# The attention stages of a vision tower: one loop staggered over token groups, one stage's product list rewritten

## The chip, the cores and the metric

The program runs on 1 core of a Trainium2 chip. A core has TensorE (PE, matrix products into the accumulation memory PSUM), VectorE (DVE), ScalarE (ACT), GpSimd (POOL) and SyncE (SP, which here issues most DMAs). Each engine works through its own instruction list in order, and the lists wait for each other by semaphores. The metric is the device time of the whole program in microseconds, lower is better.

## The reference

64 images of 96 x 96 go through a patch embedding to 36 tokens of 192 channels each (2304 tokens), and then through four layers of different kinds: attention, a feed-forward layer, a state-space scan, mixtures of experts. Two parts bear on this change. The first is a causal linear attention with a decay, within each image:

```python
q = (elu(x @ Wq) + 1) * 64**-0.5 ; k = elu(x @ Wk) + 1 ; v = x @ Wv
log_f_cum = clip(cumsum(log(clip(sigmoid(x @ Wf + bf), 1e-6))), -20, 20)
# q is scaled by exp(log_f_cum), k by exp(-log_f_cum); causal sums over tokens
h = numerator / (denominator + 1e-6) ; return (layernorm(h) * gamma + beta) @ Wo
```

The second gives full attention to the 5 tokens of an image with the lowest score, and a mean-mixing to the other 31:

```python
scores = sigmoid(n @ Wr + br) ; idx = top_k(-scores, 5)
attn_out = softmax(q @ k.T / 4) @ v @ Wo + bo                 # 12 heads of 16
pooled = sum_l scores / (sum(scores) + 1e-6) * n
mix_out = (n + scores * pooled) @ Wm + bm
merged = where(in idx, attn_out, mix_out)
```

## The kernel before

The program is a row of blocks, each with a list for every engine and a barrier at its end; activations stay in SBUF as [96 channels, 2, 2304 tokens]. All products are float32. A block's SP list also loads the next block's weights and zeroes some tables in memory. The blocks before and after the two of this change are layer norms and an output projection.

`decay_attention_block` (lines 527 to 679) takes the tokens in 8 groups of 288 (8 images). PSUM has 8 banks, four for each of two groups (`ps(j, q)`, j = 0 or 1). A loop of four passes does two groups a pass, step by step: PE makes q/k products and forget products (line 565) and values (571) of both groups; ACT and DVE make the gates (605 to 642), a running sum of logs (648) and its exponentials, and q and k (657, 659); PE makes the scores of both (579); DVE masks them (664); PE makes a row of sums with a matrix of ones and the weighted values (587, 591); DVE adds 1e-6 (670), takes a reciprocal (673) and multiplies twice (676). Nothing of the next pass is issued by PE until `S["out"]` of the group is there. POOL copies the group's tokens for the value products (553).

`mix_attention_block` (682 to 1217) is written out without a loop. PE's list is one sequence of steps: `scores`, `token_rows` (9 pairs of transposes, line 796, evicted by ACT and stored to memory so that the chosen tokens can be gathered), `values` (16 steps, 809), `picked` (transposes of the gathered tokens, 828), `keys(g)` (8 groups, 819), `queries` (837), and for each of 4 batches of 16 images `logits` (852), `turn` (transposes of the softmax, 865), `context` (880), `turn_context` (896), `attended` (904). `merged(g)`, for 8 groups, makes the mixing products (921), then adds the attended rows at the chosen places (926), in banks 6 and 7 for every g. DVE weighs and pools tokens (1112 to 1121), finds the chosen ones (1094 to 1108), makes the mixing input (1127, 1130), the selection (1142), the maximum and normalization of each batch's softmax (`top`, `normalize`), the zeroing of chosen tokens in the mixing input (`keep`, 1134) and the last addition (`add`, 1179). POOL issues the gather (759) and spreads the queries over heads (770). SP loads the mask (`kept`) as soon as it is stored. The order of these steps in each list is the order in which they are called at the end of the list's function.

Of the kernel before, what the change touches and what calls it, by code (L numbers as in the profile page):

```python
# [29 lines left out]
P = 96  # L30
# [496 lines left out]
def decay_attention_block(nc, m, w, load, x, dst):  # L527
# [13 lines left out]
    r4 = lambda a, k: a.rearrange("p (a b) -> p a b", a=k)  # L541
    with nc.Block() as block:
# [12 lines left out]
        @block.tensor  # L555
        def _(pe):
            pe.sem_inc(S["values"], 2)
            pe.wait_ge(m.loaded, m.due)
            with pe.Fori(0, GROUPS // 2) as i:
                for j in range(2):  # L560
                    g = 2 * i + j
                    pe.wait_ge(S["out"], g + 1)
                    for q, wt in enumerate((w["Wqk"], w["Wff"])):
                        for c in range(2):
                            last = nc.tensor.matmul(ps(j, q)[:, 0:N], wt[:, c, :], x[:, c, span(g, N)],
                                                    start=c == 0, stop=c == 1)
                    last.then_inc(S["products"], 1)
                    pe.wait_ge(S["copied"], g + 1)
                    for p in range(4):
                        for c in range(2):  # L570
                            last = nc.tensor.matmul(ps(j, 2 + p // 2)[0:PAIR, (p % 2) * D:(p % 2) * D + D],
                                                    s[f"x{j}"][:, c, p * PAIR:p * PAIR + PAIR], w["Wv"][:, c, :],
                                                    start=c == 0, stop=c == 1)
                    last.then_inc(S["values"], 1)
                for j in range(2):
                    g = 2 * i + j
                    pe.wait_ge(S["qk"], g + 1)
                    for p in range(4):
                        last = nc.tensor.matmul(ps(j, 0)[0:PAIR, p * PAIR:p * PAIR + PAIR],
                                                s[f"k{j}"][:, p * PAIR:p * PAIR + PAIR],  # L580
                                                s[f"q{j}"][:, p * PAIR:p * PAIR + PAIR], start=True, stop=True)
                    last.then_inc(S["scores"], 1)
                for j in range(2):
                    g = 2 * i + j
                    pe.wait_ge(S["masked"], g + 1)
                    pe.wait_ge(S["v_copied"], g + 1)
                    nc.tensor.matmul(ps(j, 3)[0:P, 0:N], m.ones[0:PAIR, 0:P],
                                     s[f"score{j}"].rearrange("p a b -> p (a b)"), start=True, stop=True)
                    for c in range(2):
                        for p in range(4):  # L590
                            last = nc.tensor.matmul(ps(j, 1 + c)[0:P, p * PAIR:p * PAIR + PAIR],
                                                    s[f"v{j}"][:, p, c * P:c * P + P], s[f"score{j}"][:, p, :],
                                                    start=True, stop=True)
                    last.then_inc(S["sums"], 1)

        @block.scalar
        def _(act):
            nc.scalar.preload_act_table_set(LOG_EXP)
            act.wait_ge(S["negb"], 1)
            with act.Fori(0, GROUPS // 2) as i:  # L600
                for j in range(2):
                    g = 2 * i + j
                    act.wait_ge(S["products"], g + 1)
# [78 lines left out]
def mix_attention_block(nc, m, w, load, x, x0, mix, work, score, kept, rows, bom, dram_score, dram_mask, dram_code):  # L682
# [36 lines left out]
    with nc.Block() as block:  # L719
# [57 lines left out]
        def _(pe):  # L777
# [22 lines left out]
            def values():  # L800
                for b in range(BATCHES):
                    for p in range(0, GB, 2):
                        u = (GB * b + p) // 2
                        if u >= 2:
                            pe.wait_ge(S["v_out"], u - 1)
# [130 lines left out]
            for g in range(1, 5):  # L936
                keys(g)
# [2815 lines left out]
```

## Time and profile before

| | us |
|---|---|
| median of 3 runs | 2731.86 |
| lowest and highest | 2727.55 to 2739.22 |
| the profiled execution | 2728.09 |
| its span, first to last instruction | 2726.3 |
| PE busy in the span | 2216.0 (81%) |
| DVE busy | 1295.8 (48%) |
| ACT busy | 1074.7 (39%) |
| POOL busy | 944.8 (35%) |
| mean granted PE clock | 0.887 |

The profiled execution's own time is what the parts of the stages add up to, and it lies 3.8 us under the median. PE's busy share is that of a pipelined engine: it is not a share of its peak. The granted clock of PE has two levels, 0.50 (1.2 GHz) and 1.00 (2.4 GHz). Times in rows count from the start of the span. A float32 product stands as two records in the trace (four products of line 565 are "x8").

### The profile page before, as it was taken

The page shows a single profiled execution, that of the slowest core. Times are in us where ns is not written, and L with a number is a line of the kernel's source. Part 1 is how long each engine was busy: PE and PEld are TensorE (multiplying, and loading weights), DVE is VectorE, ACT ScalarE, POOL GpSimd, SP SyncE. Part 2 cuts the span into 40 slices and gives each one's busy share as a digit, 9 for nine tenths or more (in the row PEclk, how much of TensorE's full clock was granted, in tenths as well). Part 3 has the DMA queues.
Part 4 walks back from the last instruction along what each step waited for, and adds up shares of the span by engine and source line. Part 5 has one row for each costly group of instructions (what it writes and reads, how often), then busy time and mean ns, then how long its engine had stood idle before and what let it go on. Part 6 is the DMA issues. An engine that isn't in the chain of part 4 may idle for free. (4 is left out here: it accounts for less than half of the span.)

```text
span 2726.3 us, 39098 instructions
## 1 busy us (share of the span) xinstructions
PE 2216.0 (81%) x10708; PEld 1468.3 (54%) x10708; DVE 1295.8 (48%) x2165; ACT 1074.7 (39%) x2327; POOL 944.8 (35%) x826
## 2 busy tenths in 40 slices
PE   7886897979998789897857777762999969993995
PEld 5663554434554557444423333341878747883884
DVE  2555612047886223216679999941111126773111
ACT  0325314256665222425666666541323224220332
POOL 0000301005662100000068888823434331554665
PEclk9778858978999889998879999965999979996997
DMA  4001201010000310100000000002555541001675
GB/s 139 19 16 34 63 1 58 13 49 1 0 0 1 96 51 0 36 4 10 5 1 0 0 0 0 0 26 68 177 159 170 149 110 45 9 10 37 173 180 139
DMA packets 88723, 139.66 MB, mean 51 GB/s; under 512 B 32749, under 2 KB 67431, under 8 KB 85324
## 3 DMA queue, kind: packets, MB, share of 16 engines
q1 hardware_dynamic: 67688, 121.05, 13.7%
q0 software_dynamic: 20960, 17.72, 4.2%
q8 instruction: 34, 0.56, 0.1%
q14 instruction: 41, 0.34, 0.1%
HBM read 113.07 MB, written 23.89 MB: 50 GB/s over the span
## 5 line engine op out<-in xcount | busy, mean ns | idle before, releaser
L3373 DVE TENSOR_TENSOR scratch<-scratch,psum 128x512 f32<-128x512 f32 (+1 forms) x116 | 73.9, 637 | 483.3 <-ACT scratch L3351 483.3
L2369 POOL TENSOR_TENSOR scratch<-scratch 128x864 f32<-128x864 f32 x128 | 257.5, 2014 | 30.8 <-DVE scratch L2423 27.9
L2423 DVE TENSOR_TENSOR_SCAN scratch<-psum,scratch 128x864 f32<-128x864 f32 x128 | 250.4, 1956 | 22.0 <-POOL scratch L2349 5.1
L1481 POOL TENSOR_TENSOR scratch<-full,scratch 128x576 f32<-128x576 f32 x96 | 134.8, 1405 | 267.2 <-ACT scratch L1437 244.0
L2322 ACT ACTIVATE psum<-full,rates 128x280 f32 (+1 forms) x384 | 170.4, 486 | 113.9 <-DVE scratch L2423 113.9
L3299 PE MATMUL psum<-scratch,full 128*128 128x256 f32 (+1 forms) x928 | 212.3, 372 | 0.0
L2248 PE MATMUL psum<-scratch,identity 128*128 128x512 f32 (+1 forms) x512 | 208.5, 532 | 0.0
L3299 PEld LDWEIGHTS psum<-scratch,full 128*128 128x128 f32 (+1 forms) x928 | 162.0, 188 | 39.2 <-issue 27.6
L3218 POOL DMA_INDIRECT scratch<-rows,scratch x108 | 103.6, 959 | 212.0 <-PE psum L3281 185.3
L3351 ACT ACTIVATE scratch<-psum 128x512 f32<-128x512 f32 (+1 forms) x116 | 64.6, 557 | 245.8 <-PE psum L3303 245.8
L3314 PE MATMUL psum<-full,scratch 128*128 128x192 f32 (+1 forms) x928 | 154.6, 326 | 0.0
L3236 POOL DMA_INDIRECT sums<-scratch x92 | 139.0, 1511 | 42.7 <-issue 20.1
L1527 DVE TENSOR_TENSOR_SCAN scratch<-psum,scratch 128x288 f32<-128x288 f32 x192 | 134.8, 744 | 35.4 <-ACT psum L1453 27.7
L3314 PEld LDWEIGHTS psum<-full,scratch 128*128 128x128 f32 (+1 forms) x928 | 149.7, 180 | 0.0
L2504 POOL DMA_INDIRECT pairs<-full x108 | 107.6, 997 | 113.9 <-DVE full L2721 83.7
L2548 PE MATMUL psum<-full,weights 96*116 (+1 forms) x576 | 127.4, 382 | 0.0
L2248 PEld LDWEIGHTS psum<-scratch,identity 128*128 128x128 f32 x512 | 89.5, 190 | 67.1 <-issue 61.9
L3303 PE MATMUL psum<-scratch,full 64*128 64x256 f32 (+1 forms) x928 | 121.7, 381 | 0.0
L2362 POOL TENSOR_TENSOR scratch<-full 128x864 f32 (+1 forms) x8 | 16.3, 2034 | 295.4 <-DVEq L2387 295.4
L232 PE MATMUL psum<-scratch,mean_weights 96*96 96x288 f32 x352 | 98.7, 438 | 22.4 <-ACT scratch L249 22.4
L2548 PEld LDWEIGHTS psum<-full,weights 96*116 96x116 f32 x576 | 104.8, 182 | 21.3
L2412 DVE TENSOR_TENSOR scratch<-scratch,psum 128x864 f32<-128x864 f32 (+1 forms) x128 | 112.8, 882 | 6.3 <-ACT scratch L2309 6.3
(492 smaller groups left out, 4317.6 us busy)
## 6 DMA issues: line engine op xcount, KB each, us to landing
full<-a_w SPq DMA_DIRECT2D x24, 1152.0 KB, 5.0
full<-f_Wgu SPq DMA_DIRECT2D x22, 696.0 KB, 5.4
full<-a_w SPq DMA_DIRECT2D x24, 576.0 KB
full<-f_W SPq DMA_DIRECT2D x16, 576.0 KB, 4.0
full<-f_Wdown SPq DMA_DIRECT2D x22, 348.0 KB
sums<-zeros SPq DMA_DIRECT2D x24, 288.0 KB
scratch<-patches SPq DMA_DIRECT2D x8, 864.0 KB, 4.6
full<-sums SPq DMA_DIRECT2D x24, 288.0 KB, 5.9
```

Of the source, the lines that this page charges most:

```text
L1481: nc.gpsimd.tensor_tensor(s[f"b{p % 2}"], delta[:, part(p):part(p) + 1, span(i, N)].broadcast_to([128, 2, N]), s[f"bc{p % AHEAD}"], ALU.mu ...
L1527: nc.vector.tensor_tensor_scan(s[f"h{p % 2}"][:, e, :], a[e], s[f"b{p % 2}"][:, e, :], 0.0, ALU.mult, ALU.add).then_inc(S["scan"], 1)
L2248: last = nc.tensor.matmul(acc[:, lo:hi], m.identity[:], s[f"y{q % YS}"][:, lo:hi], start=False, stop=q == STATES - 1)
L2322: last = nc.scalar.activation(bl(a[q % 2][:, c * N:c * N + N])[:, :, 1:L], bl(dt[:, c, span(i, N)])[:, :, 1:L], ACT.Exp, scale=rates[:, c, ...
L2369: nc.gpsimd.tensor_tensor(s[f"b{q % 2}"], s["dtx"], s[f"bc{q % 2}"].broadcast_to([128, C, N]), ALU.mult).then_inc(S["b"], 1)
L2412: nc.vector.tensor_tensor(by_chunk(s[f"y{q % YS}"])[:, 0:own, :], s[f"h{q % 2}"][:, 0:own, :], m.psum[:, 7:8, 0:N].broadcast_to([128, own, ...
L2423: nc.vector.tensor_tensor_scan(flat(s[f"h{q % 2}"]), a[q % 2], flat(s[f"b{q % 2}"]), 0.0, ALU.mult, ALU.add).then_inc(S["scan"], 1)
L2548: last = nc.tensor.matmul(up(n)[:, b, q * TWO:q * TWO + TWO], each[:, c, k * chunk:k * chunk + chunk], x[:, c, span(i, TWO)], start=c == 0 ...
L3236: nc.gpsimd.indirect_dma_start(out=sums[j], in_=s[f"y{j}"][:, h, :], in_offset=None, compute_op=ALU.add, out_offset=bass.IndirectOffsetOnA ...
L3299: nc.tensor.matmul(out(q, a), wt[:, q, cols(a)], x[:, 0, :], start=a == 0, stop=False)
L3303: last = nc.tensor.matmul(out(q, a), wt[half, 2, cols(a)], x[half, 1, :], start=False, stop=a == 1)
L3314: last = nc.tensor.matmul(m.psum[0:HALF, 6 + j, h * D:h * D + D], s[f"hidden{j}"][:, k, h * HALF:h * HALF + HALF], wb[f"wd{j}"][:, k, :], ...
```

## The change

In the decaying attention the loop is staggered by one group. Products and values of group 0 stand ahead of it; each step then issues the products of group g+1, the scores of g, the values of g+1 and the sums of g; the last group's scores and sums stand behind it. A loop of three passes holds two such steps, and a seventh stands alone. The weighted values go to banks 2 and 3 instead of 1 and 2 (the last 72 columns to the free end of bank 3), so that bank 1 is free for the next products. The inverse of the row sums is taken by ACT, as exp(-ln(x + 1e-6)), instead of DVE's add and reciprocal, and the division is done in three pieces.

In the merged stage the key products come first, two of them between the token rows, each waiting for its own half's eviction alone; the value products go to banks 6 and 7 and stand between logits, turns and contexts, and each batch's context waits only for its own values. `merged` is split into `mixing` (the products with Wm) and `place` (the attended rows), odd groups in banks 0 and 1. DVE's list moves `top(0)` ahead of the selection, does the pooling and the `keep` one half of the channels at a time, and brings `top(2)`, `top(3)` and `normalize(3)` forward. The pooling uses the tile of the mask as its buffer, so SP loads the mask last and behind `S["pooled"]`.

On PE, one pass of the loop of the decaying attention; before, from the second group's products to the end of the pass (565 products, 571 values, 579 scores of both groups, 587 and 591 sums):

```order
L565 MATMUL psum<-full,weights 128x288 x3
L571 MATMUL psum<-weights,scratch 72x192 x8
L579 MATMUL psum<-scratch 72x72 x8
L587 MATMUL psum<-scratch,ones 96x288
L591 MATMUL psum<-scratch 96x72 x8
L587 MATMUL psum<-scratch,ones 96x288
L591 MATMUL psum<-scratch 96x72 x8
```

After, one step of the loop (578 products and 587 values of group g+1, 595 scores and 603, 607 sums of group g):

```order
L578 MATMUL psum<-full,weights 128x288 x3
L595 MATMUL psum<-scratch 72x72 x4
L583 REGISTER_ALU
L587 MATMUL psum<-weights,scratch 72x192 x8
L603 MATMUL psum<-scratch,ones 96x288
L607 MATMUL psum<-scratch 96x72 x8
```

The scores now have the next group's products ahead of them, and the sums its values.

On PE, the first half of the merged stage; before (785 scores, 796 token rows, 809 values, 828 picked, 819 keys, 837 queries, 852 logits, 865 turn):

```order
L785 MATMUL psum<-full,weights 96x384 x12
L796 MATMUL psum<-identity,full 128x96 x36
L809 MATMUL psum<-weights,full 36x192 x128
L828 MATMUL psum<-identity,full 96x64 x10
L819 MATMUL psum<-full,weights 96x288 x4
L837 MATMUL psum<-scratch,weights 96x320 x4
L819 MATMUL psum<-full,weights 96x288 x16
L852 MATMUL psum<-full,scratch 32x36 x32
L819 MATMUL psum<-full,weights 96x288 x4
L852 MATMUL psum<-full,scratch 32x36 x32
L865 MATMUL psum<-identity,scratch 100x128 x4
```

After, from the same start (838 scores, 849 token rows, 873 keys, 863 values, 882 picked, 891 queries, 906 logits):

```order
L838 MATMUL psum<-full,weights 96x384 x12
L849 MATMUL psum<-identity,full 128x96 x16
L873 MATMUL psum<-full,weights 96x288 x4
L849 MATMUL psum<-identity,full 128x96 x12
L873 MATMUL psum<-full,weights 96x288 x4
L849 MATMUL psum<-identity,full 128x96 x8
L873 MATMUL psum<-full,weights 96x288 x24
L863 MATMUL psum<-weights,full 36x192 x32
L882 MATMUL psum<-identity,full 96x64 x10
L891 MATMUL psum<-scratch,weights 96x320 x4
L863 MATMUL psum<-weights,full 36x192 x32
L906 MATMUL psum<-full,scratch 32x36 x32
```

All keys stand ahead of the values, four of the 16 value steps ahead of the picked tokens and the rest behind the queries.

On PE, one batch in the tail of the merged stage; before (896 turn_context, 921 mixing, 926 placing, 865 turn, 904 attended, 880 context):

```order
L896 MATMUL psum<-weights,scratch 96x20 x8
L921 MATMUL psum<-full,weights 96x288 x4
L926 MATMUL psum<-full,scratch 96x288 x2
L865 MATMUL psum<-identity,weights 100x128 x4
L904 MATMUL psum<-weights,coef 40x192 x4
L880 MATMUL psum<-scratch,weights 32x96 x32
L921 MATMUL psum<-full,weights 96x288 x4
L926 MATMUL psum<-full,scratch 96x288 x2
```

After (947 turn_context, 970 mixing, 982 placing, 933 context, 919 turn, 955 attended):

```order
L947 MATMUL psum<-weights,scratch 96x20 x8
L982 MATMUL psum<-full,scratch 96x288 x4
L933 MATMUL psum<-scratch,weights 32x96 x32
L919 MATMUL psum<-identity,weights 100x128 x4
L955 MATMUL psum<-weights,coef 40x192 x4
L970 MATMUL psum<-full,weights 96x288 x4
L947 MATMUL psum<-weights,scratch 96x20 x8
L970 MATMUL psum<-full,weights 96x288 x4
```

The placings of two groups now stand together, each some steps behind its mixing product.

The diff, cut to its core:

```diff
+    def summed(j, c, p):
+        bank, at = (3, N) if c and p == 3 else (2, c * N + p * PAIR)
+        return ps(j, bank)[0:P, at:at + PAIR]
+
+    def staggered(engine, first, both, last):
+        first(0, 0)
+        with engine.Fori(0, GROUPS // 2 - 1) as i:
+            both(2 * i, 0)
+            both(2 * i + 1, 1)
+        both(GROUPS - 2, 0)
+        last(GROUPS - 1, 1)
...
-                    pe.wait_ge(S["out"], g + 1)
-                    for q, wt in enumerate((w["Wqk"], w["Wff"])):
+            def values(g, j):
+                pe.wait_ge(S["copied"], g + 1)
+                pe.wait_ge(S["out"], g + 1)
...
+            def both(g, j):
+                products(g + 1, 1 - j)
+                scores(g, j)
+                values(g + 1, 1 - j)
+                sums(g, j)
...
+            def inverse(g, j):
+                act.wait_ge(S["sums"], g + 1)
+                nc.scalar.activation(s[f"den{j}"], ps(j, 3)[0:P, 0:N], ACT.Ln, bias=m.eps[0:P, 1:2]).then_inc(S["den"], 1)
+                act.wait_ge(S["den"], g + 1)
+                nc.scalar.activation(s[f"den{j}"], s[f"den{j}"], ACT.Exp, scale=-1.0).then_inc(S["recip"], 1)
+
+            def both(g, j):
+                step(g + 1, 1 - j)
+                inverse(g, j)
...
-                    nc.vector.tensor_scalar(s[f"den{j}"], ps(j, 3)[0:P, 0:N], 1e-6, None,
-                                            ALU.add).then_inc(S["den"], 1)
-                    nc.vector.reciprocal(s[f"den{j}"], s[f"den{j}"]).then_inc(S["recip"], 1)
+            def divide(g, j):
+                dve.wait_ge(S["recip"], g + 1)
+                first, rest = 3 * PAIR, g * N + 3 * PAIR
+                nc.vector.tensor_tensor(dst[:, 0, span(g, N)], ps(j, 2)[0:P, 0:N], s[f"den{j}"], ALU.mult)
+                nc.vector.tensor_tensor(dst[:, 1, bass.ds(g * N, first)], ps(j, 2)[0:P, N:N + first],
+                                        s[f"den{j}"][:, 0:first], ALU.mult)
+                nc.vector.tensor_tensor(dst[:, 1, bass.ds(rest, PAIR)], ps(j, 3)[0:P, N:N + PAIR],
+                                        s[f"den{j}"][:, first:N], ALU.mult).then_inc(S["out"], 1)
+
+            def both(g, j):
+                gates(g + 1, 1 - j)
+                mask(g, j)
+                decays(g + 1, 1 - j)
+                scaled(g + 1, 1 - j)
+                divide(g, j)
...
+    wide = lambda g: 0 if g % 2 else WIDE_BANK
...
-            sp.dma_start(kept, dram_mask[1:2, :].broadcast_to([P, T])).then_inc(S["kept_loaded"], 16)
+            sp.wait_ge(S["pooled"], 1)
+            sp.dma_start(kept, dram_mask[1:2, :].broadcast_to([P, T])).then_inc(S["kept_loaded"], 16)
...
+            def mixing(g):
+                if g >= 2:
+                    pe.wait_ge(S["out"], g - 1)
+                elif g:
+                    pe.wait_ge(S["sub"], BATCHES)
+                else:
+                    pe.wait_ge(S["v_out"], BATCHES * GB // 2)
+                    pe.wait_ge(S["mixed"], 2)
+                for c in range(2):
+                    for k in range(2):
+                        nc.tensor.matmul(m.psum[0:P, wide(g) + c, 0:N], w["Wm"][:, k, c * P:c * P + P],
+                                         mix[:, k, span(g, N)], start=k == 0, stop=False)
+
+            def place(g):
...
+                for c in range(2):
+                    step(nc.vector.tensor_tensor(kept, x[:, c, :], mix[:, 0, :], ALU.mult))
+                    last = nc.vector.tensor_reduce(s["pooled"][:, c, :], bl(kept), AXX, ALU.add)
```

## Rows read from the trace of the kernel before

Columns of the windows view: the stretch and its length, busy us of PE, PE's weight loads, DVE, ACT and POOL with the number of instructions, the granted PE clock, DMA's share and GB/s. Columns of a timeline: start, us, engine, line, operation, output<-input, shape, how many in a row, and in brackets the idle time before it and what ended that.

**Rows 1.** Windows view, the two stages: busy per engine, clock, DMA.
```profile
84.30:190.90 106.60, 85.73 (x400) 69.80 (x400) 54.23 (x96) 22.05 (x49) 5.06 (x8) 0.69 0.02 8
272.50:425.30 152.80, 137.08 (x1118) 84.45 (x1118) 61.98 (x61) 35.62 (x76) 25.87 (x13) 0.69 0.10 29
```

**Rows 2.** Timeline, decaying attention, PE and the last DVE result.
```profile
110.80 4.20 PE L565 MATMUL psum<-full,weights 96*128 x8
...
117.58 2.10 PE L565 MATMUL psum<-full,weights 96*128 x8
...
119.52 2.76 PE L571 MATMUL psum<-weights,scratch 96*72 96x192 f32 x16
...
126.54 2.19 PE L579 MATMUL psum<-scratch 64*72 64x72 f32 x16 [4.26 <-DVE scratch L659]
...
128.66 1.27 PE L587 MATMUL psum<-scratch,ones 72*96 72x288 f32 x2
...
132.24 1.21 PE L587 MATMUL psum<-scratch,ones 72*96 72x288 f32 x2
...
132.97 1.95 DVE L673 RECIPROCAL scratch<-scratch 96x288 f32<-96x288 f32 x1
...
189.97 0.82 DVE L676 TENSOR_TENSOR full<-psum,scratch 96x288 f32 x2 [0.16 <-DVE scratch L673]
```

**Rows 3.** Windows view, three stretches at one clock level each.
```profile
91.50:97.00 5.50, 5.50 (x31) 4.35 (x28) 1.22 (x3) 1.79 (x4) 0.67 (x1) 1.00 0.00 0
101.50:110.80 9.30, 9.21 (x52) 8.02 (x51) 4.85 (x9) 0.00 (x0) 0.00 (x0) 0.50 0.00 0
337.25:412.00 74.75, 69.63 (x572) 43.40 (x572) 15.07 (x28) 9.12 (x25) 3.96 (x3) 0.50 0.00 1
```

**Rows 4.** Timeline, merged stage: one shape at both clock levels.
```profile
283.52 0.82 PE L796 MATMUL psum<-identity,full 96*128 96x96 f32 x8
...
289.73 2.38 PE L796 MATMUL psum<-identity,full 96*128 96x96 f32 x12 [2.94 <-ACT scratch L986]
```

**Rows 5.** Timeline, first half of the merged stage.
```profile
289.19 1.00 ACT L986 ACTIVATE scratch<-psum 128x384 f32<-128x384 f32 x2 [3.00 <-DMA token_rows<-scratch]
...
292.04 22.95 PE L809 MATMUL psum<-weights,full 96*36 96x192 f32 x256
...
309.91 0.91 POOL L759 DMA_INDIRECT full<-token_rows,scratch  x1 [0.30 <-issue]
...
315.14 4.95 DVE L1130 TENSOR_TENSOR full<-full 96x4608 f32<-96x4608 f32 x1
...
319.64 6.39 POOL L770 TENSOR_TENSOR scratch<-coef,weights 96x480 f32<-96x480 f32 x4 [8.82 <-ACT coef L1012]
...
325.53 2.18 PE L819 MATMUL psum<-full,weights 96*96 96x288 f32 x8 [0.59 <-ACT full L999]
...
330.41 0.77 PE L852 MATMUL psum<-full,scratch 96*32 96x36 f32 x64
...
331.26 9.95 POOL L770 TENSOR_TENSOR scratch<-coef,weights 96x480 f32<-96x480 f32 x4 [5.23 <-PE psum L852]
...
338.86 1.09 PE L865 MATMUL psum<-identity,scratch 128*100 128x128 f32 x4 [4.87 <-DVE scratch L1165]
```

**Rows 6.** DMA view: issue to landing of the gather.
```profile
full<-token_rows,scratch POOLq DMA_INDIRECT x5, 3.6
```

**Rows 7.** Timeline, PE in the tail of the merged stage.
```profile
364.23 2.75 PE L896 MATMUL psum<-weights,scratch 128*96 128x20 f32 x16
...
366.81 4.13 PE L921 MATMUL psum<-full,weights 96*96 96x288 f32 x8
...
370.87 2.23 PE L926 MATMUL psum<-full,scratch 42*96 42x288 f32 x4
...
376.42 1.51 PE L904 MATMUL psum<-weights,coef 96*40 96x192 f32 x8 [1.17 <-ACT coef L1035]
...
377.86 1.53 PE L880 MATMUL psum<-scratch,weights 36*32 36x96 f32 x64
```

More of the change, by code:

```diff
@@ L596, in _, with first, last @@
+            def first(g, j):
+                products(g, j)
+                values(g, j)
+            def both(g, j):
[3 more added lines that the diff above has]
+                sums(g, j)
+            def last(g, j):
+                scores(g, j)
+                sums(g, j)
+            staggered(pe, first, both, last)
         @block.scalar
@@ new lines, in inverse @@
+            def inverse(g, j):
[6 more added lines that the diff above has]
+                inverse(g, j)
+            staggered(act, step, both, inverse)
@@ L679, in decay_attention_block, with first, last, mix_attention_block @@
+            def first(g, j):
+                gates(g, j)
+                decays(g, j)
+                scaled(g, j)
+            def both(g, j):
[4 more added lines that the diff above has]
+                divide(g, j)
+            def last(g, j):
+                mask(g, j)
+                divide(g, j)
+            staggered(dve, first, both, last)
     finish(nc, sems)
-def mix_attention_block(nc, m, w, load, x, x0, mix, work, score, kept, rows, bom, dram_score, dram_mask, dram_code):
+def mix_attention_block(nc, m, w, load, x, x0, mix, keys_out, score, kept, rows, bom, dram_score, dram_mask, dram_code):
@@ L787, in scores, with token_rows @@
                     last.then_inc(S["product"], 1)
-            def token_rows():
-                for u in range(RT // 2):
+            def token_rows(first, end):
+                for u in range(first, end):
                     if u >= 2:
@@ L918, in merged @@
                     pe.wait_ge(S["bom"], 64)
-                for c in range(2):
-                    for k in range(2):
-                        nc.tensor.matmul(m.psum[0:P, WIDE_BANK + c, 0:N], w["Wm"][:, k, c * P:c * P + P],
-                                         mix[:, k, span(g, N)], start=k == 0, stop=False)
                 pe.wait_ge(S["attended_out"], b + 1)
@@ L987, in token_rows, with values @@
                                          ACT.Copy).then_inc(S["rows"], 1)
-            def values():
-                for u in range(BATCHES * GB // 2):
+            def values(first, end):
+                for u in range(first, end):
                     act.wait_ge(S["v"], u + 1)
@@ L1048, in _ @@
             scores()
[L1049 to L1050 removed]
+            token_rows(0, 4)
+            keys(0)
+            token_rows(4, 7)
+            keys(1)
+            token_rows(7, RT // 2)
+            for g in range(2, GROUPS):
+                keys(g)
+            values(0, 4)
             picked()
[L1052 to L1053 removed]
             act.wait_ge(S["bq"], 1)
```

332 lines of the change are left out of this document (153 added, 179 removed).

## The prediction

> **What bounds the kernel now.** I read the windows view first. The change touches two stages, and they are 106.6 us and 152.8 us of the span of 2726.3 us [rows 1]. In both PE is the busiest engine (85.7 of 106.6, 137.1 of 152.8), DMA is nearly idle, and the granted clock averages 0.69, between the two levels 0.50 (1.2 GHz) and 1.00 (2.4 GHz). So a stage can gain in two ways: PE idles less, and what it does runs at the high level. Nothing outside the two stages is edited.
>
> Second, the timeline of one pass of the decaying attention (two groups of 288 tokens, four passes, 26.6 us each by [rows 1]). The reader is to see three things in [rows 2]. PE issues products and values of both groups, then waits 4.26 us for DVE's q and k. The same eight records of products take 4.20 us at the start of a pass and 2.10 us a few us later (1.94 from their start to the values' start, 117.58 to 119.52): that is the clock. And a DVE reciprocal of 1.95 us stands per group between the sums and the next pass, though DVE has 54 us of work in 106. [Rows 3] give the clock: 1.00 while PE goes on without a break, 0.50 through the scores and sums that follow the wait.
>
> Third, the merged stage [rows 5]: token rows held up 3.00 us by a DMA, values next, then seven key products that each wait for an eviction (0.59 us here), then a wait of 4.87 us for the first normalized softmax. After that wait the clock is 0.50 for the 74.75 us to 412, although PE is busy for 69.6 of them [rows 3]. There the order of PE's list is the end of the stage, at half speed.
>
> **Part 1: the decaying attention staggered.** Per group the change takes from DVE a small add and the reciprocal (1.95), puts a Ln and an Exp on ACT (an estimate of 0.5 each: ACT's 49 instructions of the stage take 22.05 us [rows 1]), and divides in three pieces where there were two (0.82 a pair; a third of 72 columns, at most 0.41 more). It adds no matmul. PE runs products of group g+1, scores of g, values of g+1, sums of g.
>
> PE's work for one group, at the high level: products 1.94 and values 2.60 (2.76 less the overlap with the next) [rows 2]. Scores and sums are only shown at 0.50: scores 2.19/2 = 1.10, and ones product plus sums 132.24 - 128.66 = 3.58. Small matmuls do follow the clock elsewhere: the 96-column transposes take 0.82/8 = 0.10 ahead of a wait of PE of 2.94 us and 2.38/12 = 0.20 behind it, a ratio of two as between the levels [rows 4]. Halved they are 0.55 and 1.8, so a group is 6.9 us; unhalved 9.2. I take 7.1, near the halved end, because of those rows.
>
> Does anything longer than 7.1 close the loop? For group g+1, DVE and ACT go from products to q and k in under 6.9 us for two groups together (119.68 to 126.54 [rows 2]), so one group's chain lies beside the values and sums and is ready about when the next products end. The other chain: sums of g, Ln and Exp (1.0), division (1.2), then DVE's first instruction for g+2. That is 2.2 us against next products of 1.94: a delay of some 0.3 us on DVE, which has over 2 us to spare ahead of the mask. The values of g+2 wait for that division as well, but stand behind the scores, 0.5 us later. So PE sets the period. What is late next if a term grows: the division, which would hold the values.
>
> Sum. The first 10 us are unchanged (low clock, as at the start now). By my count the first sums end 15.0 us into the stage; six more groups of 7.1 make 57.6; the last group pays its scores, mask behind a division, sums, inverse and division alone, 6.8. That is 64.4 us against 106.6: -42. I take -41 for the branches of a longer loop body. Bounds: with 9.2 a group, -25; with the whole loop at 0.50 (products 4.0, values twice 2.6, scores 1.1, sums 3.6 = 13.9 a group) 111 + 4 = 115, +9.
>
> **Part 2: the merged stage.** The matmuls are the same. Keys 0 and 1 fill the gap of the token rows, keys 2 to 7 follow and no longer wait for the other half's eviction, and values go between the softmaxes; mixing products are issued ahead of the attended rows that they are added to, odd groups in banks 0 and 1.
>
> First half, on before's time axis. Scores end at 283.5; nine pairs of token rows (0.41 each) and two keys (2.1 each) with about 1.5 of waits end at 293; six keys at 2.1 end at 305.6; with an eviction of 0.5 and four value steps (22.95/16 = 1.4 each) PE is at 312. The picked tokens can't come sooner: their last gather is issued until 310.8 and lands 3.6 later, 314.4 [rows 5, 6]. The load of the mask is moved behind SP's other loads and behind the pooling, and may share the DMA engines with that gather; nothing stands behind it on SP's queue, and its reader comes over 10 us later. Picked, copy and queries: 4.1, and 0.5 to evict: 319.0. Then POOL spreads the queries, 6.39/4 = 1.6 each when alone; beside a large two-input DVE instruction four took 9.95 [rows 5]. DVE's last such (ending 320.1 now, 0.5 later because the pooling is in four pieces) holds it, so the first logits go at 320.6 + 3.2 = 323.8, while PE does four value steps. From there PE has four logits (0.77 each [rows 5]), eight value steps, two turns and a context at half their low-clock times: 16.5, to 340.5, and an eviction: 341. The wait of over 2 us before the picked tokens is like the one of 2.94 after which the transposes run at 0.50 [rows 4]; I add 2 us of low clock: mixing starts at 343. That wait, and not the key evictions, is what is late there now.
>
> Tail. From there PE has 8 mixing products (4.06 at 0.50), 8 placings (2.2), 4 context turns (2.58), 4 attended (1.44), 3 contexts (1.5), 2 turns (1.1) [rows 5, 7]: 72.9 us at 0.50. At 1.00 a mixing is 2.18, as the key products of the same shape [rows 5], the rest about half: 40 with small waits. No wait in the list is longer than the filler ahead of it, by the same durations. Which level? These are the same small products as now, with waits of PE already short in before's tail, and the clock stayed at 0.50 for 75 us. So I take the tail low but for its beginning (some 11 us of low-clock work, still fast) and part of the last two mixings, which stand back to back: 72.9 - 5.3 - 3 = 64.6. End 343 + 64.6 + 1 (last addition) = 408.5 against 425.3: **-17**. Bounds: all high -41, all low from the start -8.
>
> **Sum.** -41 - 17 = -58 on the profiled 2728.1: 2670. The median shown is 3.8 above that run: **2674 us**.
>
> **Rivals.**
> A. The tail keeps the high clock (fillers leave it no break): -41 -41 = -82, 2650. For it: nothing in the new list waits long. Against it: 75 us at 0.50 with PE 93% busy. 17%.
> B. The loop takes 9 to 10 us a group, since small products don't speed up or the division holds the values: -25 -17, 2690. For it: the division chain is only just covered. 17%.
> C. The clock goes back and forth in the staggered loop: half of its groups at 13.9 instead of 7.1 cost 4 x 6.8 = 27, so -14 -17, 2701. For it: PE passes from one group's banks to the next four times in a period, and each pass hangs on a semaphore. Against it: a pass of before loses the clock only at its wait of 4.26 us [rows 2, 3]. 10%. The Trainium skill (TensorE: Matmul & The Clock Gate, section "A second HAM failure mode: psum-queue depth-cycling") tells of such a kernel: cycling through PSUM banks each iteration leaves PE many short idles between its groups of matmuls, and its clock moves between the levels. By that rule C would be the result; no row of before shows it.
> D. Slower. Short waits between the groups keep the clock at 0.50 through both stages: +9 in the loop; in the merged stage keys, values and the other products of the first half at twice the time (about 94 us from 284, to 378), and the tail 72.9: 452 against 425, +26. Total +35, 2767. It decides once the loop never rises. Against it: before rises in each of its four passes. 3%.
> E. The waits only move: ACT, now holding Ln and Exp of the inverse between two groups, delays both and the stages keep their length. 3%, 2725 to 2740.
> My forecast holds 50%, with 2658 to 2686 as its own range.
>
> **How the numbers follow.** The range 2643 to 2706 takes in the forecast, A, B and C with what their terms may miss on the inner side, and leaves out D, E and the outer parts of A and C, about 15%. 0.5% is 13.7 us, about what a measurement tells from no change: faster 0.94, same 0.03, slower 0.03.
>
> **What would show it.** In the profile after: the decay stage at 63 to 68 us with a clock near 0.9, no RECIPROCAL in it, PE idle almost only at its ends; scores at about half their 2.19 for two. In the merged stage keys without waits for ACT, PE waiting about 2 us for the gather, the normalize wait of 4.87 gone, and the tail at 0.50 over most of its length, mixing at 4.1. If scores and sums stand at 1.1 and 3.6 with the clock at 1.00, the halving was wrong; if ACT or DVE ends PE's waits in the loop, the period was; if the tail reads 1.00, the last term was.

## The result and the profile after

The changed kernel takes 2633.8 us (median of 4 runs, 2630.73 to 2642.58) against 2732.3 (4 runs, 2727.55 to 2739.22): a ratio of 0.9641, 95% interval 0.9614 to 0.9668, or -98.5 us. The forecast was 2674 with a range of 2643 to 2706: the sign was right, the forecast gain of 58 us too small. The profiled execution is the longest of the four, 2642.58 us with a span of 2640.8.

The two stages in the windows view (columns as in [rows 1], which they answer to), and under them the loop of the first and the second half of the other:

```profile
84.73:149.90 65.17, 61.33 (x400) 50.54 (x400) 36.69 (x89) 30.36 (x65) 6.03 (x8) 0.93 0.04 13
230.22:335.99 105.77, 98.31 (x1118) 64.17 (x1119) 61.17 (x64) 36.30 (x77) 23.82 (x14) 0.92 0.14 42
89.75:144.00 54.25, 52.66 (x367) 43.72 (x365) 33.60 (x81) 27.02 (x59) 4.76 (x6) 1.00 0.00 0
281.25:335.00 53.75, 51.31 (x874) 35.64 (x870) 25.02 (x36) 13.49 (x34) 7.68 (x6) 1.00 0.01 2
```

The instructions on PE are as many as before (400 and 1118); what changed is idle time and above all the clock, 0.93 and 0.92 where both had 0.69. Measured from PE's first product of a stage to its first product in the next block, the decaying attention went from 107.6 us (84.32 to 191.94) to 66.1 (84.73 to 150.80), the merged stage from 154.1 (272.52 to 426.60) to 105.8 (230.22 to 335.99): -41.5 and -48.3.

One period of the staggered loop, in the timeline; it answers to [rows 2]:

```profile
98.20 2.15 PE L578 MATMUL psum<-full,weights 96*128 x8
98.41 0.50 ACT L653 ACTIVATE scratch<-psum,eps 96x288 f32<-96x288 f32 x1 [0.96 <-PE psum L607]
98.94 0.44 ACT L655 ACTIVATE scratch<-scratch 96x288 f32<-96x288 f32 x1
100.20 0.22 DVE L710 TENSOR_TENSOR full<-psum,scratch 96x72 f32 x1
100.29 0.73 PE L595 MATMUL psum<-scratch 64*72 64x72 f32 x8
100.95 2.82 PE L587 MATMUL psum<-weights,scratch 96*72 96x192 f32 x16
103.61 0.65 PE L603 MATMUL psum<-scratch,ones 72*96 72x288 f32 x2
104.10 1.50 PE L607 MATMUL psum<-scratch 72*96 72x72 f32 x16
```

No PE row has a bracket: PE waits for nothing, and the next products start at 105.43, 7.23 us after these. The sums of the group before end at 98.36, its division at 100.42, 0.5 us ahead of the values that hang on it.

The merged stage on PE, from the six keys to the third mixing product; it answers to [rows 5, 7]:

```profile
249.64 12.10 PE L873 MATMUL psum<-full,weights 96*96 96x288 f32 x48
262.32 5.40 PE L863 MATMUL psum<-weights,full 96*36 96x192 f32 x64 [0.59 <-ACT full L1068]
268.95 0.73 PE L882 MATMUL psum<-identity,full 64*96 64x64 f32 x10 [1.22 <-DMA full<-token_rows,scratch]
270.64 4.55 PE L891 MATMUL psum<-scratch,weights 96*96 96x320 f32 x8 [0.96 <-ACT scratch L1075]
275.12 8.18 PE L863 MATMUL psum<-weights,full 96*36 96x192 f32 x64
...
299.67 2.18 PE L970 MATMUL psum<-full,weights 96*96 96x288 f32 x8 [0.59 <-ACT scratch L1062]
...
307.38 1.46 PE L947 MATMUL psum<-weights,scratch 128*96 128x20 f32 x16
308.77 1.22 PE L982 MATMUL psum<-full,scratch 42*96 42x288 f32 x8
...
312.20 2.18 PE L970 MATMUL psum<-full,weights 96*96 96x288 f32 x8
```

Two things are to be seen. The mixing product (970) takes 2.18 us where before's took 4.13 [rows 7]: the clock is 1.00 from 281 to the end of the stage. And the placings (982), now two in a row, take 1.22 us for eight records, where four records took 2.23: more than the clock's factor of two.

### The profile page after: what moved, and what is told of

It reads as the page before. It is cut to its first block and busy times, and to the rows that moved or that the text cites. A ratio compares the mean times of both kernels' runs of the same rounds, so it can differ in the third digit from the quotient of the medians.

```text
span 2640.8 us, 39110 instructions
## 1 busy us (share of the span) xinstructions
PE 2159.0 (82%) x10708; PEld 1431.7 (54%) x10708; DVE 1276.5 (48%) x2160; ACT 1085.0 (41%) x2343; POOL 943.1 (36%) x826
## 5 line engine op out<-in xcount | busy, mean ns | idle before, releaser
L2580 POOL DMA_INDIRECT pairs<-full x108 | 107.8, 998 | 114.3 <-DVE full L2797 84.1
L3379 PE MATMUL psum<-scratch,full 64*128 64x256 f32 (+1 forms) x928 | 122.2, 382 | 0.0
```

The lines of the kernel that those rows point to most:

```text
L3379: last = nc.tensor.matmul(out(q, a), wt[half, 2, cols(a)], x[half, 1, :], start=False, stop=a == 1)
```

## Experiments

The stage's length below is always that from PE's first product in it to PE's first product in the next block. Its tail is counted from the end of the last value product (line 863 of the changed kernel) to the same point; the new first half is what lies before. The changed kernel was profiled a second time as a measure for the others: its tail took 36.9 us in both profiles, its first half 68.9 in the first and 66.4 in the second. An edit of the tail is therefore judged by the tail.

| | time, us | ratio to before, 95% | merged stage, us | its new tail, us |
|---|---|---|---|---|
| before, in the same sessions | 2727.0 to 2730.1 | | 154.1 | |
| changed kernel again | 2631.9 | 0.9646 (0.9619 to 0.9673) | 103.3 | 36.9 |
| staggered attention alone | 2698.3 | 0.9880 (0.9854 to 0.9905) | 157.0 | |
| merged stage alone | 2680.6 | 0.9815 (0.9790 to 0.9840) | 103.3 | 36.9 |
| break ahead of the tail | 2648.6 | 0.9708 (0.9680 to 0.9736) | 112.2 | 43.3 |
| old tail | 2669.9 | 0.9784 (0.9755 to 0.9812) | 138.2 | 70.0 |
| before without its break | 2725.9 | 0.9990 (0.9975 to 1.0004) | 155.3 | |
| no fillers | 2671.2 | 0.9783 (0.9750 to 0.9816) | 142.4 | 73.5 |
| placings apart | 2653.0, one run | | 122.2 | 53.3 |
| paired, no fillers | 2639.4 | 0.9672 (0.9649 to 0.9695) | 115.6 | 47.4 |
| apart, with more products | 2643.3 | 0.9703 (0.9669 to 0.9736) | 114.3 | 46.2 |
| mixing bunched | 2636.7 | 0.9649 (0.9627 to 0.9672) | 105.9 | 37.7 |
| staggered, reciprocal on DVE | 2647.9 | 0.9707 (0.9685 to 0.9729) | 105.8 | 36.9 |
| logs, no stagger | 2720.0 | 0.9962 (0.9946 to 0.9977) | 154.1 | |
| no wait for the gather | 2627.7 | 0.9623 (0.9607 to 0.9639) | 101.2 | 36.9 |

### The parts alone, and the change again

> The kernel before with the staggered decaying attention alone; its merged stage is the old one. If the two stages gain independently of each other: -41.6 us, as the block starts of the two traces give for this stage (84.32 to 191.94 before, 84.73 to 150.80 after), so about 2690, stage near 65 us with the clock at 1.00 through the loop. Rival: the measured -98.5 holds some 8 us more than the two stages' -90 in the profiled executions, and they are this stage's: about 2682.

> The kernel before with the new merged stage alone. By the forecast's term (tail at 0.50) -17, about 2715. By the trace of the changed kernel (tail at 1.00 whatever the block ahead did) -48, about 2684, the stage near 104 to 106 us.

> The changed kernel once more. Time 2634 within 6 us. In the profiled execution shown so far the blocks behind the merged stage gave back 5 us against before (offset -90.6 at the end of the stage, -85.5 at the end of the program). If that is a variation from run to run of the later blocks, the offset at the end differs by some us in this profile while the two stages keep -41.6 and -48.3; if it follows from the change, it comes out at -85 again.

The edits are before with one of the two new functions, and the changed kernel as it is. The staggered attention took 66.2 us in its stage (84.15 to 150.36), as in the changed kernel, so the first theory holds for the stage; but its program gained only 32 us. Its profile is 41.6 us ahead at the end of the stage and 28.1 at the end of the program: unedited blocks gave back the rest, 3 us in the merged stage. The merged stage alone took 103.3 us, 50.8 less; the -17 of the forecast is out. The parts' medians sum to -81 and the whole to -98; most of these 17 us lie in blocks that no edit touches. One of these, where the same products come after the same wait, first in the first profile of the changed kernel, then in the second (timeline, PE):

```profile
476.12 5.48 PE L1322 MATMUL psum<-full,weights 96*128 x8 [3.39 <-DVEq L1366]
...
484.23 5.20 PE L1322 MATMUL psum<-full,weights 96*128 x8
```

```profile
473.66 4.54 PE L1322 MATMUL psum<-full,weights 96*128 x8 [3.39 <-DVEq L1366]
...
479.53 2.85 PE L1322 MATMUL psum<-full,weights 96*128 x8
```

The same code, the same wait of 3.39 us: once the second eight records still run at 0.50, once at 1.00, and PE's stretch in the block is 38.6 us or 30.8. That answers the third expectation: the offset at the end was -96.9 instead of -85.5, the stages the same within 2.5 us. It varies from run to run; a few us of a median are the later blocks' clock and not the edit.

The 2.5 us are in the first half of the merged stage, and again they are clock. In the second profile (timeline, PE):

```profile
272.66 4.06 PE L891 MATMUL psum<-scratch,weights 96*96 96x320 f32 x8 [0.96 <-ACT scratch L1075]
276.65 5.40 PE L863 MATMUL psum<-weights,full 96*36 96x192 f32 x64
```

In the first they took 4.55 and 8.18, behind waits of nearly the same size (1.40 for the gather here, 1.22 there; 0.96 for the copy in both).

### What sets the clock in the tail

The forecast missed here. Theory W was that waits between the old tail's steps hold the clock down; theory E that the break ahead of it does.

```diff
+                    pe.wait_ge(S["late"], 5)     # ahead of mixing(0), behind five extra spreadings on POOL
```

> The changed kernel with PE made to wait some 5.5 us right ahead of the first mixing product, for five spreadings of queries by GpSimd that nothing else needs: the place and size of the 4.87 us wait of the kernel before. Theory W (the waits inside the old tail held the clock down; a tail without waits lets it rise again): the clock falls at the break, rises within some 10 us as it did after the wait for the gather (270.6 to 280.85), so 5.5 + 5 = about +10 us against the changed kernel. Rival E (the break ahead of the tail put the clock down, and a tail of such short products doesn't raise it again): the tail stands at 0.50 to its end, 35 us become about 68, +33 and the break 5.5: about +38.

Timeline and windows of this run:

```profile
304.67 4.10 PE L981 MATMUL psum<-full,weights 96*96 96x288 f32 x8 [5.11 <-POOL scratch L832]
...
312.28 2.18 PE L981 MATMUL psum<-full,weights 96*96 96x288 f32 x8
```

```profile
302.00:308.50 6.50, 3.83 (x8) 2.35 (x9) 1.28 (x3) 0.01 (x1) 2.44 (x2) 0.50 0.01 3
308.75:342.50 33.75, 31.32 (x385) 21.41 (x383) 8.35 (x11) 5.95 (x18) 0.00 (x0) 1.00 0.01 1
```

The clock falls in the break, one mixing product runs at 0.50, then all is at 1.00 again: the tail grows by 6.4 us (36.9 to 43.3), not by 38. E is out: a break does not hold this tail down.

The old tail behind the new first half (and ScalarE's list to match). The placing now follows its mixing product for every group, and with one pair of banks each mixing product also waits for the last addition of the group before:

```diff
-    wide = lambda g: 0 if g % 2 else WIDE_BANK
+    wide = lambda g: WIDE_BANK
...
+            attended(0)
+            context(1)
+            merged(0)        # mixing(0), place(0)
+            turn_context(1)
+            merged(1)
+            turn(2)
```

> The changed kernel with the old order of the merged stage's tail behind its new first half: every mixing product stands right ahead of its own placing, all in one pair of banks, and PE waits for the addition of the group before and for the copies of the attended rows. Theory W (waits inside the tail hold the clock down): although the tail is entered at 1.00 without a break, the clock falls at its first waits and stays at 0.50 for most of it; tail about 70 us where it was 35, stage 135 to 142 against 105, time about 2666. Rival E (only the break ahead of the tail did it): the clock stays at 1.00; 35 + 4 for placings that stand alone + some 10 us of waits, tail about 50, stage 119, time about 2647.

The kernel before without the break ahead of its tail, in DVE's list:

```diff
             top(0)
-            keep()
             normalize(0)
+            keep()
```

> The kernel before with one swap in VectorE's list: the first normalization ahead of the zeroing of the chosen tokens, which takes away the wait of 4.87 us ahead of the old tail and nothing else. Theory W: the wait goes (-4 to -5), the old tail still falls to 0.50 by its own waits, stage 146 to 149 against 152, time about 2726. Rival E: without the break the old tail holds 1.00, stage about 115 to 120, time about 2695.

Windows of the old tail, then one row of the other run's timeline:

```profile
299.00:306.75 7.75, 7.12 (x110) 5.04 (x109) 3.48 (x7) 1.72 (x6) 0.00 (x0) 1.00 0.01 2
314.25:368.25 54.00, 50.21 (x258) 27.66 (x254) 6.44 (x8) 3.50 (x11) 0.00 (x0) 0.50 0.00 1
```

```profile
347.35 4.15 PE L819 MATMUL psum<-full,weights 96*96 96x288 f32 x8 [3.46 <-ACT full L999]
```

The old order, entered at 1.00 and without a break ahead of it, loses the clock by itself: it falls at 307, is back at 1.00 from 311 to 313.5, and then stands at 0.50 for 54 us. PE's waits in it are of 0.63, 1.17, 1.17 and 0.84 us. The stage is 138.2 us, W's number. In the other run the swap moved the break instead of removing it: PE waited 3.46 us for ACT three steps later, and from there to the end of the stage the clock is 0.50. That run does not tell W and E apart.

The changed kernel without fillers, its second banks kept (four batches alike):

```diff
-            mixing(0)
             turn_context(0)
             context(1)
             turn(2)
             attended(0)
-            mixing(1)
             turn_context(1)
-            place(0)
-            place(1)
+            merged(0)        # mixing(0), place(0)
+            merged(1)
```

> The changed kernel with its second pair of banks and its order, but each mixing product right ahead of its placing, so that nothing fills the times in which ScalarE copies the turned context and the attended rows: waits of PE of about 1 us, two to a batch. If waits of about 1 us are enough to hold the clock down: tail 60 to 70 us, stage 130 to 140, time about 2662. If not (it takes longer or denser ones): the waits alone, some 8 of 0.7 to 1.2, +6 to +8, stage about 112, time about 2640.

The changed kernel with its placings apart (in three batches):

```diff
             place(0)
-            place(1)
             context(2)
+            place(1)
             turn(3)
```

> The changed kernel with the two placings of a batch, which use the two halves of TensorE's rows (partitions 0 to 41 and 64 to 105), kept apart by another step in three of four batches; nothing else is moved. In the changed kernel a pair of them, eight records, takes 1.22 us. If neighbours on different row halves run beside each other: a single one takes about 1.1 at 1.00, +1 us a pair, stage +3. If a placing simply costs 0.61: stage +0.

Without fillers (timeline, windows), PE waits 0.85 us three times in all:

```profile
304.18 1.77 PE L947 MATMUL psum<-weights,scratch 128*96 128x20 f32 x16 [0.85 <-ACT scratch L1109]
...
309.85 2.23 PE L982 MATMUL psum<-full,scratch 42*96 42x288 f32 x4
```

```profile
297.00:305.00 8.00, 7.15 (x134) 5.52 (x131) 5.51 (x11) 3.11 (x8) 0.00 (x0) 1.00 0.01 2
305.50:371.00 65.50, 63.78 (x287) 34.63 (x287) 7.19 (x9) 4.15 (x13) 0.00 (x0) 0.50 0.00 1
```

That would fit W. The placings apart do not. This run, of which there is one execution, has no wait of PE in the tail behind the first 0.59:

```profile
308.77 1.21 PE L982 MATMUL psum<-full,scratch 42*96 42x288 f32 x4
...
310.83 1.58 PE L982 MATMUL psum<-full,scratch 42*96 42x288 f32 x4
...
314.80 4.16 PE L970 MATMUL psum<-full,weights 96*96 96x288 f32 x8
```

```profile
299.75:311.50 11.75, 11.75 (x195) 8.83 (x196) 3.26 (x6) 2.77 (x8) 0.00 (x0) 1.00 0.01 1
311.75:325.00 13.25, 13.25 (x46) 8.18 (x44) 1.62 (x2) 1.79 (x5) 0.00 (x0) 0.50 0.01 1
328.75:342.00 13.25, 13.25 (x44) 8.29 (x40) 2.20 (x3) 1.19 (x4) 0.00 (x0) 0.50 0.00 1
```

By the profile PE is busy 13.25 of 13.25 us and yet at 0.50. A single placing takes 1.21 us at 1.00, the pair 1.22: the two row halves do run beside each other, worth 1.1 us a pair. The Trainium skill (TensorE: Matmul & The Clock Gate, section "Part 3: Packing small matmuls — row/col tiling") tells of matmuls on different rows of the array that run concurrently; the 1.21 and 1.22 agree. But the tail grew by 16.4 us (36.9 to 53.3), not 3: keeping the pairs apart also lost the clock. So W fell as the whole cause, and theory P (the pairing keeps the clock) was set against it.

No fillers again, with the pairs (the edit is shown against the run without fillers, four batches alike):

```diff
             turn_context(1)
-            merged(0)
-            merged(1)
+            mixing(0)
+            mixing(1)
+            place(0)
+            place(1)
```

> As the run without fillers (mixing products of a batch only after the turned context, with waits of PE of 0.85 us a batch, clock at 0.50 from 305 to the end of the stage, tail 74 us), but with the two placings of a batch next to each other, as in the changed kernel. Theory W (the short waits lose the clock): it is lost again, stage 138 to 143. Theory P (neighbouring placings, which run beside each other on the two row halves, are what keeps the clock; alone they lose it, as the run with the placings apart did without any wait): the clock stays at 1.00, stage about 105 + 3 = 108, time about 2635 to 2640.

```profile
303.25:310.00 6.75, 6.75 (x20) 4.53 (x20) 0.00 (x0) 0.54 (x2) 0.00 (x0) 0.50 0.01 2
310.25:316.75 6.50, 5.65 (x103) 3.79 (x102) 2.28 (x3) 1.25 (x3) 0.00 (x0) 1.00 0.01 3
317.00:323.50 6.50, 6.50 (x15) 3.92 (x15) 0.00 (x0) 0.54 (x2) 0.00 (x0) 0.50 0.00 0
323.75:330.50 6.75, 5.90 (x104) 4.06 (x103) 2.28 (x3) 1.19 (x4) 0.00 (x0) 1.00 0.01 2
```

With the same waits and the pairs kept the clock falls after each wait but rises again: 115.6 us, nearer to P (108) than to W (138 to 143). The tail is 10.5 us longer than the changed kernel's by the waits with what they do to the clock; in the run without fillers it is 26.1 longer still. Between these two runs only the order of two steps differs, but it does two things: the placings stand alone, and the two mixing products no longer stand together. Is it pairing as such, or how much short work stands between full-size products?

The placings apart, with more products (the kernel's output is as before, since nothing reads the bank):

```diff
+            def dense(b):
+                pe.wait_ge(S["prob_out"], b)
+                for k in range(4):
+                    nc.tensor.matmul(m.psum[0:P, TURN, 0:N], w["Wm"][:, k % 2, 0:P], mix[:, k % 2, span(0, N)],
+                                     start=k % 2 == 0, stop=k % 2 == 1)
...
             place(0)
+            dense(3)
             context(2)
             place(1)
```

> The run with the placings apart, with four further products of the shape of the mixing products (96 rows, 96x288) behind the first placing of two of the batches, written to a bank that nothing reads; they are extra work of about 2.1 us each time at 1.00. With the placings apart and no wait of PE the clock fell at 311.6 and 328.7 and the stage was 122 us. If the mix of work decides: the clock holds 1.00, stage 103 to 105 + 3.5 (single placings) + 4.3 (extra products) = 111 to 113. If pairing as such decides: it falls as before, stage 122 + 4 or more.

The changed kernel with its mixing products bunched (and two of DVE's steps exchanged to match):

```diff
             turn_context(1)
-            place(0)
-            place(1)
             context(2)
             turn(3)
             attended(1)
-            mixing(2)
+            place(0)
+            place(1)
             turn_context(2)
+            mixing(2)
             mixing(3)
```

> The changed kernel with the pairs of placings kept, but the third to sixth mixing products issued two at a time, so that six short steps (turned contexts, context, softmax transposes, attended, pair of placings, turned contexts: 6.6 us at 1.00) stand between mixing products where four or five (4.8 us) did; by the durations of the trace PE waits for nothing. If pairing as such decides: the clock holds, stage 103 to 106, time as the changed kernel. If the mix of work decides: it falls in one or more of these stretches, and each costs 3 to 7 us as in the run with paired placings and waits: stage 108 to 120.

Windows, first the run with more products, then the bunched one:

```profile
299.25:331.25 32.00, 31.99 (x365) 21.88 (x366) 7.34 (x12) 5.74 (x17) 0.00 (x0) 1.00 0.01 2
331.50:334.75 3.25, 3.25 (x8) 1.61 (x6) 0.43 (x1) 0.00 (x0) 0.00 (x0) 0.50 0.00 0
335.00:342.00 7.00, 7.00 (x36) 3.96 (x34) 0.75 (x1) 0.65 (x2) 0.00 (x0) 1.00 0.00 0
```

```profile
299.25:333.60 34.35, 33.42 (x392) 22.93 (x392) 8.74 (x14) 6.44 (x20) 0.00 (x0) 1.00 0.01 1
```

Four more full-size products (2.18 us) behind a single placing hold the clock where it fell without them; it falls only in the third batch, which got none. That also repeats, in a second run without waits, that single placings lose the clock. So pairing as such isn't needed. But in the bunched run, with the pairs kept, some 6 us of short steps between mixing products lose nothing, which the mix-of-work expectation had as a loss; nor does a wait of 0.83 us for DVE, which that expectation had not foreseen (tail 37.7 us). Shown for these lists is: the order of the steps alone, without any wait, can lower the clock; single placings among short steps did; with pairs or further full-size products it held. Short waits lower it in some of these orders and not in others. What the chip counts is not settled by these runs.

### The logs and the gather

The changed kernel with the inverse on DVE, ahead of the division, and ACT's Ln and Exp of the sums taken out:

```diff
+                nc.vector.tensor_scalar(s[f"den{j}"], ps(j, 3)[0:P, 0:N], 1e-6, None, ALU.add)
+                nc.vector.reciprocal(s[f"den{j}"], s[f"den{j}"])
```

> The changed kernel with the inverse of the row sums back on VectorE (add 0.45 and reciprocal 1.95) and off ScalarE; the loop stays staggered. VectorE then has 7.1 us of work a group against a period of 7.23, and the values of two groups on wait for a division that ends some 3.5 us behind the sums instead of 2.2, PE 0.6 us late. If the clock stays at 1.00: a period of 8.0 to 8.5, stage 65 + 6 to 9 = 71 to 74, time about 2641. If such waits cost the clock: a period up to 13.9, stage 90 or more, 2660. If the logs were no part of the gain: stage 65, 2633.

And the kernel before with the logs in its own loop:

```diff
+                    nc.scalar.activation(s[f"den{j}"], ps(j, 3)[0:P, 0:N], ACT.Ln,
+                                         bias=m.eps[0:P, 1:2]).then_inc(S["den"], 1)
...
-                    nc.vector.reciprocal(s[f"den{j}"], s[f"den{j}"]).then_inc(S["recip"], 1)
```

> The kernel before, its loop of two groups a pass as it was, with the inverse taken by ScalarE as exp(-ln(x + 1e-6)) instead of VectorE's add and reciprocal. PE does not wait for the division there, so only the last pass can gain: -1 to -2 us, stage 105. If the reciprocal had been part of what bounds the loop: up to 4 x 2 us, stage 98.

The staggered loop with DVE's reciprocal (timeline):

```profile
105.22 2.15 PE L578 MATMUL psum<-full,weights 96*128 x8
105.90 1.95 DVE L703 RECIPROCAL scratch<-scratch 96x288 f32<-96x288 f32 x1
109.04 2.79 PE L587 MATMUL psum<-weights,scratch 96*72 96x192 f32 x16 [1.01 <-DVE full L709]
...
113.49 2.15 PE L578 MATMUL psum<-full,weights 96*128 x8
```

PE waits 1.01 us a group for the division, the period is 8.27, the stage 76.6 us against 66.1 to 67.4 in profiles with the logs, somewhat more than the 71 to 74 expected, and the clock stays at 1.00 through the loop (88.25 to 149.5). So the logs are worth 9 to 10 us, but only in the staggered loop: in the old one the stage became about 2 us shorter (105.2, against 107.3 and 107.6 in two profiles of the unedited stage and 110.0 in a third); the rest of the median's 8.7 us is in later blocks. And a wait of 1 us a period needn't cost the clock; in the tail one of 0.85 did.

The changed kernel with more values ahead of the gathered tokens (and in DVE's list the selection moved behind the last normalization):

```diff
-            values(0, 4)
-            picked()
-            queries()
-            values(4, 8)
+            values(0, 6)
+            picked()
+            values(6, 7)
+            queries()
+            values(7, 11)
```

> The changed kernel with six value steps instead of four ahead of the picked tokens, one between them and the queries, and the selection moved behind the last normalization on VectorE. It takes away PE's waits of 1.22 and 0.96 us for the gather and the copy, after which the clock is at 0.50 from 270.6 to 280.85. If those waits brought the clock down: it stays at 1.00 through the whole stage behind its first 6 us, -2 for the waits and -5 for the low clock, stage 98, time about 2625. Rival: GpSimd's spreading of the queries, held by VectorE's large additions until 278, sets the first logits (279.8 at the earliest, 283.2 now): PE waits there instead and gains 3 us at most.

```profile
236.25:331.50 95.25, 87.91 (x1110) 59.46 (x1108) 60.98 (x63) 34.02 (x74) 24.68 (x13) 1.00 0.12 37
```

Both had a part. The waits brought the clock down, and without them it is 1.00 for 95 us; but PE then waits for POOL's spreading and the softmaxes, in pieces of 0.2 to 0.6 us, and the stage is 101.2 us, 2 to 4.6 less than the two profiles of the changed kernel. Its first half is 64.3 us against 66.4 and 68.9; its tail is the same. The medians, 2627.7 and 2631.9, are not told apart.

## Why the prediction missed

**Part 1, the staggered loop: its mechanism right.** Forecast -41, measured -41.5. Products 2.09 from start to start (1.94 said), scores 0.66 (0.55), values 2.66 (2.60), ones and sums 1.82 (1.8): 7.23 a group against 7.1. The halving of the small products, drawn from the transposes of [rows 4], held; rivals B, D and E are out. So is C: this loop stands at 1.00 for 54 us. The Trainium skill (TensorE: Matmul & The Clock Gate, section "A second HAM failure mode: psum-queue depth-cycling") tells of a kernel that cycles through PSUM banks and whose clock moves between the levels; the trace of this loop does not agree. The division chain was 2.06 us (2.2) and closed nothing. That the sum came out to half a us has some luck in it: the first sums ended 13.6 us into the stage (15.0 said), six groups took 43.4 (42.6), and the last group's own work took 7.9 (6.8).

**Part 2, first half: its length nearly right, its steps partly.** Mixing starts 69.5 us into the stage (70.5 said), and 66.9 in the second profile. PE waited 1.22 us for the gather (over 2 said) and 0.96 for the copy. The low clock behind them was put at 2 us; it cost 5 in the first profile, where queries and four value steps took 4.55 and 8.18 against 2.40 and 5.40 in the run without these waits, and 1.7 in the second (4.06 and 5.40). Token rows, keys and the first values were 2 us faster than said. The reading that seven key products of before each wait for an eviction was too much: by its timeline six stand ahead of the wait of 4.87 us, and three of them wait (0.87, 0.59 and 0.59 us).

**Part 2, tail: the failed step.** "So I take the tail low but for its beginning": 64.6 us and 1 for the last addition, where PE and the addition took 35.0 (299.67 to 334.65). That is 30.6 of the 31 us that the merged stage beat its -17 by. The ground given, the same small products with short waits stayed at 0.50 before, took the level for a property of the steps. It is one of their order: with old tail and no fillers the same steps stand at 0.50 for most of it, with the placings apart for half of it, and paired and filled at 1.00. Filled and paired the tail takes 36.9 us, paired without fillers 47.4, filled with the placings apart 53.3, with neither 73.5. Rival A was the right one, at 17%, but its reason, that fillers leave no break, is only part of it: the pairs, which it didn't name, count for as much or more. Its 40 us and 1 for the last addition were 6 too many, 4 of them in the placings: it priced eight at 1.1 us, and four pairs cost 4.9 instead of 8.8.

**The rest.** The stages give -89.8, the medians -98.5. The two profiles of the changed kernel differ by 11 us, about 8 of them in one later block; no step of the forecast spoke of these blocks.

The signs named ahead came out so: no reciprocal, PE idle at the loop's ends alone, keys without waits but for the first values' 0.59, the normalize wait gone; the tail at 1.00, which was named as what would show the last term wrong.

## What to carry to other kernels

Read the granted clock as a result of the order of PE's list: a long stretch at 0.50 with PE nearly always busy can come back to 1.00 when small products on different row halves are made neighbours and full-size products are put between them, as it did here. Price a re-ordered stretch at both levels and look for that before choosing one. And judge an edit by its own part of its own stage as well as by the median: between two executions a block that no edit touches differed by 8 us, and the unedited half of a stage by 2.5.

## What was not expected of the hardware

- By the profile PE can be busy for 13.25 us on end without a wait and be at 0.50 throughout (placings apart, one execution). The Trainium skill (TensorE: Matmul & The Clock Gate, section "Why this matters for your kernels") has TensorE kept continuously busy for the full clock; here busy was not enough, and the measurement decides.
- Two placings on rows 0 to 41 and 64 to 105 take 1.22 us together, and one alone takes 1.21.
- After the same wait of 3.39 us PE's stretch in one block took 38.6 or 30.8 us in two executions of one kernel.
